# First-pass score tiles issued two at a time, and one ring of three PSUM bank pairs for both passes

### Which function is being tuned?

```python
def block(x):                                    # x: (4, 1024, 128), 16 heads of 64
    x = x + layernorm(attention(layernorm(x)))
    x = x + layernorm(fourier_mix(layernorm(x)))
    return x

def attention(x):
    q = heads(x @ Wq); k, v = heads(x @ Wk), heads(x @ Wv)      # (4, 16, 1024, 64)
    dots = einsum('bhid,bhjd->bhij', q, k) * 64 ** -0.5
    dots = dots + rel_bias(rel_emb)                              # by bucket of j - i
    attn = softmax(dots, axis=-1)
    return merge(einsum('bhij,bhjd->bhid', attn, v)) @ Wo + bo
```

### Which lines change?

The order string of TensorE now has first-pass tiles in six adjacent pairs (`11`) and four alone, of 16 in a period; before, all 16 stood alone. All score tiles of both passes take the three bank pairs `pre`, `st[0]`, `st[1]` in turn, in the order of TensorE's work; a tile waits for the row maximum or the exponential of the tile three places earlier. The orders of ScalarE and VectorE and the offsets are new as well. The target of a small memset (`gate`) has eight columns in place of two.

```diff
-PE_ORDER = 'V1221qVV1q221VVV12V12V21mVV12V1v221v21Vt21Vy12t21yVV1m2q21Vq'
-PE_FIRST = {'V': -11, '1': 10, '2': 0, 'q': 6, 'm': 1, 'v': 2, 't': -2, 'y': -2}
-ACT_ORDER = 'EHHEqEqHHEEHHEHEHEHEvHEvEHHtEEHtHEHEqHEq'
-ACT_FIRST = {'E': -1, 'H': -2, 'q': 6, 'v': 2, 't': -2}
-DVE_ORDER = 'NRqRNNRqGRqNNRRNGRNRmNRNGRNvRNvRNNRyRNRNyGmRNq'
-DVE_FIRST = {'N': -1, 'R': 9, 'q': 5, 'G': -3, 'm': 1, 'v': 2, 'y': -2}
+PE_ORDER = 'V11q22qVV12q22VV11V2V2m2V11VV11vV2221v211VVtV11y21tV2y12m2qV'
+PE_FIRST = {'V': -11, '1': 11, 'q': 5, '2': 0, 'm': 1, 'v': 2, 't': -2, 'y': -2}
+ACT_ORDER = 'qHHqEEHqHEEEHHHEEHEHvHEEEvHHEtHHtEEHHqEE'
+ACT_FIRST = {'q': 5, 'H': -2, 'E': 0, 'v': 2, 't': -2}
+DVE_ORDER = 'NRqRqNRNqRNGqNNRRNGNmNRRRRNvNNRGNvRRRyRNRNyGmN'
+DVE_FIRST = {'N': -1, 'R': 10, 'q': 4, 'G': -3, 'm': 1, 'v': 2, 'y': -2}
...
+USERS = [turn for turn in turns(PE_ORDER, PE_FIRST) if turn[0] in '12']
+USE = {turn: place for place, turn in enumerate(USERS)}
...
+            def scores(turn):
+                return (pre, st[0], st[1])[USE[turn] % 3]
+
+            def pe_scores_free(pe, turn):
+                if USE[turn] >= 3:
+                    what, a = USERS[USE[turn] - 3]
+                    pe.wait_ge(rowmax_done if what == '1' else exp_done, a + 1)
...
-                wait(pe, rowmax_done, a)
+                pe_scores_free(pe, ('1', a))
+                dst = scores(('1', a))
...
-                    last = nc.tensor.matmul(pre[:, 512 * half:512 * half + 512], high[rows, u % 4, 128 * tile:128 * tile + 128],
+                    last = nc.tensor.matmul(dst[:, 512 * half:512 * half + 512], high[rows, u % 4, 128 * tile:128 * tile + 128],
...
-                wait(pe, exp_done, a - 1)
-                dst = st[tile % 2]
+                pe_scores_free(pe, ('2', a))
+                dst = scores(('2', a))
...
-                nc.scalar.activation(P32[:, a % RING, :], st[a % 2][:, :], ACT.Exp).then_inc(exp_done, 1)
+                nc.scalar.activation(P32[:, a % RING, :], scores(('2', a))[:, :], ACT.Exp).then_inc(exp_done, 1)
```

More of the change, by code:

```diff
@@ L154, in build @@
         mcol = sb("mcol", [128, 2, NT], f32)
-        gate = sb("gate", [128, 2], f32)
+        gate = sb("gate", [128, 8], f32)
         mrow = sb("mrow", [NT, 128], f16)
@@ L688, in dve_rowmax @@
                 dve.wait_ge(pre_done, a + 1)
-                nc.vector.memset(gate[:, a % 2:a % 2 + 1], 0.0)
-                nc.vector.tensor_tensor_reduce(out=pre[:, :], in0=pre[:, :], in1=toep[:, u % 4, 128 * tile:128 * tile + N],
+                nc.vector.memset(gate[:, a % 8:a % 8 + 1], 0.0)
+                banks = scores(('1', a))
+                nc.vector.tensor_tensor_reduce(out=banks[:, :], in0=banks[:, :], in1=toep[:, u % 4, 128 * tile:128 * tile + N],
                                                scale=1.0, scalar=-3.0e38, op0=ALU.add, op1=ALU.max,
@@ L700, in dve_near @@
                 dve.wait_ge(st_done, a + 1)
-                nc.vector.tensor_tensor(st[a % 2][:, lo:hi], st[a % 2][:, lo:hi], near[:, u % 4, lo - first:hi - first],
+                banks = scores(('2', a))
+                nc.vector.tensor_tensor(banks[:, lo:hi], banks[:, lo:hi], near[:, u % 4, lo - first:hi - first],
                                         ALU.add).then_inc(near_done, 1)
```

### What does the profiler show before the change?

The page is one execution under the profiler, slowest core; times in us unless marked ns, Lnnn a source line. Parts: engine busy times, 40 slices in busy tenths (PEclk is TensorE's granted clock), DMA queues, the critical chain, the costliest instruction groups (busy, mean ns, idle before and its releaser), DMA issues.

```text
span 1431.0 us, 42182 instructions
## 1 busy us (share of the span) xinstructions
PE 1322.6 (92%) x17558; PEld 830.6 (58%) x17558; DVE 1164.5 (81%) x3004; ACT 1169.3 (82%) x1375; POOL 1118.3 (78%) x569
## 2 busy tenths in 40 slices
PE   5269999999999999999999999999999999999834
PEld 2015666666666666666666666666666666666634
DVE  6478888888888888888888888888888888888376
ACT  3049888888888888888988888888898888989644
POOL 6029888888888888888888888888888888889823
PEclk9999999999999999999999999999999999999967
DMA  5433322223333332222333333222223333320202
GB/s 157 114 85 86 82 65 78 66 56 86 87 86 86 86 82 69 78 68 53 83 86 86 86 86 86 75 72 71 57 73 86 86 86 87 86 81 8 60 1 60
DMA packets 66080, 109.79 MB, mean 77 GB/s; under 512 B 10881, under 2 KB 28929, under 8 KB 65729
## 3 DMA queue, kind: packets, MB, share of 16 engines
q1 hardware_dynamic: 65888, 107.10, 28.1%
HBM read 53.35 MB, written 3.24 MB: 40 GB/s over the span
## 4 chain that ended last, share of the span: by engine, by line
PE 85%; POOL 4%; issue 3%; DVE 2%; ACT 2%; DMA 1%; SPq 0%; POOLq 0%; DVEq 0%; ACTq 0%
PE st L573 30%; PE pre L559 11%; PE pv L588 9%; PE pv L590 9%; PE pv L589 8%; PE aux L608 7%; PE aux L636 5%; PE aux L619 3%; POOL PP L679 3%; PE aux L629 2%; PE aux L597 1%; POOL ys L480 0%; DMA q<-mrow 0%; ACT ys L460 0%; ACT P L644 0%
## 5 line engine op out<-in xcount | busy, mean ns | idle before, releaser
L679 POOL TENSOR_TENSOR PP<-P,PP 128x1024 f16<-128x1024 f32 x512 | 1077.0, 2136 | 231.0 <-ACT PP L652 230.8
L690 DVE CUSTOM_DVE_ANT_0 pre<-pre,toep 128x1024 f32<-128x1024 f32 x512 | 633.1, 1237 | 71.0 <-issue 64.6
L644 ACT ACTIVATE P<-st 128x1024 f32<-128x1024 f32 x512 | 515.1, 1021 | 49.7 <-DVE st L701 48.9
L652 ACT ACTIVATE PP<-P 128x1024 f16<-128x1024 f32 x512 | 526.5, 1056 | 4.2
L573 PE MATMUL st<-q,k 128*128 128x512 f16 x2048 | 512.7, 381 | 3.0 <-ACT P L644 2.3
L588 PE MATMUL pv<-V,PP 128*128 128x65 f16 x4096 | 414.6, 193 | 4.6 <-POOL PP L679 3.2
L590 PE MATMUL pv<-V,PP 128*128 128x65 f16 x4096 | 412.4, 195 | 1.6 <-issue 1.6
L589 PE MATMUL pv<-V,PP 128*128 128x64 f16 x4096 | 413.5, 193 | 0.0
L588 PEld LDWEIGHTS pv<-V,PP 128*128 128x128 f16 x4096 | 378.4, 99 | 54.1 <-issue 30.2
L589 PEld LDWEIGHTS pv<-V,PP 128*128 128x128 f16 x4096 | 379.7, 97 | 19.1
L590 PEld LDWEIGHTS pv<-V,PP 128*128 128x128 f16 x4096 | 380.1, 97 | 0.0
(11 more groups left out here) (98 smaller groups left out, 972.3 us busy)
## 6 DMA issues: line engine op xcount, KB each, us to landing
toep<-brow_d SPq DMA_DIRECT2D x64, 480.0 KB, 4.5
q<-hiT SPq DMA_DIRECT2D x128, 128.0 KB, 2.6
k<-hiT SPq DMA_DIRECT2D x128, 128.0 KB, 2.4
near<-erow_d SPq DMA_DIRECT2D x64, 154.0 KB, 3.5
q<-loT SPq DMA_DIRECT2D x64, 128.0 KB, 2.5
k<-loT SPq DMA_DIRECT2D x64, 128.0 KB, 2.4
k<-far_d SPq DMA_DIRECT2D x64, 64.0 KB, 2.1
PP<-L_attn_x SPq DMA_DIRECT2D x4, 512.0 KB, 7.2
```

The source lines that it names most:

```text
L644: nc.scalar.activation(P32[:, a % RING, :], st[a % 2][:, :], ACT.Exp).then_inc(exp_done, 1)
L652: nc.scalar.activation(PP[:, u % 2, j, 0, :], P32[:, a % RING, :], ACT.Copy).then_inc(ph_done, 1)
L679: nc.gpsimd.tensor_tensor(PP[:, u % 2, j, 1, :], P32[:, a % RING, :], PP[:, u % 2, j, 0, :], ALU.subtract).then_inc(lo_done, 1)
L690: nc.vector.tensor_tensor_reduce(out=pre[:, :], in0=pre[:, :], in1=toep[:, u % 4, 128 * tile:128 * tile + N], scale=1.0, scalar=-3.0e38, o ...
```

### How fast was the old version?

| | |
|---|---|
| median time | 1433.13 us |
| profiled execution, its time | 1432.77 us |
| its span in the profile | 1431.0 us |
| TensorE matmul busy | 1322.6 us (92%) |
| VectorE busy | 1164.5 us (81%) |
| ScalarE busy | 1169.3 us (82%) |
| GpSimd busy | 1118.3 us (78%) |
| TensorE's share of the chain that ended last | 85% |

### What was predicted before the run?

The prediction took TensorE's own stream to bound the steady stretch. Six switches saved per period, 41 us over 32 periods, gave 1392 us without waits; 10 us for waits made it 1402 us, 1388 to 1426 in 8 of 10 cases.

### Did it help?

The edit saved 2.4% of the run time.

The kernel after the change takes 1399.05 us in the median (1396.68 to 1399.76); the kernel before takes 1433.15 us (1433.1 to 1433.34) in the same comparison. The ratio is 0.9759, with a 95% interval of 0.9742 to 0.9776: 34.1 us faster.

A forecast was written before the change was run, and what follows sets the result against it.

The forecast's parts named there:

- TensorE alone sets the steady time: Steady stretch: TensorE's matmuls fill 300.00 of 300.00 us, so only time taken off its own stream shortens it.
- six switches less in each period: TensorE's stream: six of ten groups per 16-tile period become pairs, saving 6 x 0.215 = 1.3 us of 39.56 us.
- a lone first-pass tile costs 0.43 us: TensorE's chain: 0.32 us for the tile plus 0.11 on the second pass behind it; about 0.215 is streaming.
- a second tile right behind pays no switch: First-pass pairs on TensorE: two tiles in a row pay the 0.215 us of entering and leaving row groups once.
- weights aren't loaded ahead at a switch: Entering and leaving TensorE's row groups: about 0.11 us on either side in which weights aren't loaded ahead.
- the prediction's sum: TensorE over 32 periods: 1.3 us saved in each, 41 us in all, giving 1392 us if nothing else waits.
- The 10 us taken off for waits: Steady stretch: part of the saving lost to waits for free bank pairs, taken as 10 us.
- The waits that the prediction feared in the steady stretch: TensorE waiting for bank pairs, where two pairs stand close or three second-pass tiles precede a first-pass one.
- the few tenths that were named: Size of the feared bank waits in the steady stretch: a few tenths of a microsecond per period.
- The prediction's strongest rival: TensorE pairs save nothing, shared ring adds half a microsecond per period: near 1449 us; slower by over 0.2% had 0.13.

### Why was the prediction right?

The prediction was 1402 us, 1388 to 1426, faster with a chance of 0.80. Measured were 1399.05 us.

*What bounds the kernel.* The prediction held that TensorE alone sets the steady time. It did: from 600 to 900 us it is busy 299.85 of 300 us after the change, 300.00 before.

*The main cause: six switches less in each period.* The prediction read from the chain of waits that a lone first-pass tile costs 0.43 us, of which half is streaming and half is the price of entering and leaving the row groups, and that a second tile right behind pays no switch. This is shown. The second tile takes 0.22 us in the chain of the changed kernel, the period falls from 39.56 to 38.36 us, and over 32 periods that is 38 us. With all six pairs taken apart, the shared ring of banks and the other engines' orders kept, the kernel took 1435.55 us, no faster than before, and the period was 39.53 us: 1.17 of the 1.20 us are the adjacency. With three pairs taken apart it took 1418.52 us, about half way. With the first pass taken out of the row groups but every order kept, it took 1433.73 us, as before the change. And in the kernel before, the first pass taken out of the row groups cost 7 us, not the 110 us that two matmuls side by side would save if switching were free.

*What fills the price of a switch.* The Trainium skill, "TensorEngine Tiling (Array Packing)", Key Properties, says that changing the tiling mode, not just the tile, drains the TensorE. It gives no price for that; the traces put about 0.215 us on going in and out together. Whether a drain or weight loads that can't go ahead of the switch fill that time is not told apart here. The prediction's words, that weights aren't loaded ahead at a switch, fit the trace (the loads start with the tile's own matmuls at 711.72) but were not tested by themselves.

*The size.* Without waits the prediction's sum was 6 x 0.215 us in each of 32 periods, 41 us. One pair of the six saves only half of its switch: its second tile waits for ScalarE's exponential to free its bank pair, and its weight loads start 0.32 us after the first tile's. That is 0.11 us a period, 3.5 us in all, and leaves about 38 us of the sum. The measured period gives 32 x 1.20 = 38.4 us. Two smaller differences work against each other in it: one lone tile takes 0.39 us in place of 0.32, and an output projection that is not behind a tile takes 0.89 us, where it took 1.03 in the kernel before:

```profile
709.62 1.03 PE aux L636 x8
```

*The 10 us taken off for waits.* The prediction took 10 us off, for waits in the steady stretch. The real loss is 41 - 34 = 7 us. Half of it is that one pair. The rest comes at the end, which the prediction did not look at, so that its allowance came out near is in part luck. The last transpose of row maxima, in the kernel before and in the kernel after:

```profile
1327.24 0.27 PE L597 MATMUL aux<-identity,mcol 128*8 128x128 f32 x1
```

```profile
1289.75 0.27 PE L610 MATMUL aux<-identity,mcol 128*8 128x128 f32 x1
```

It is 37.5 us earlier, but the span ends only 1431.0 - 1397.1 = 33.9 us earlier: 3.6 us are given back behind it. The chains of both kernels go from there over ScalarE's and GpSimd's last work on the tiles to the last values products. These begin 26.2 us behind the transpose in the kernel before and 28.3 us in the kernel after, 2.1 us later. Then comes the clock: the same 75 values matmuls, in the kernel before and in the kernel after (span of the stretch, busy time of TensorE and of its weight loads first; the granted clock is third from the end):

```profile
1353.40:1356.20 2.80, 2.50 (x75) 2.38 (x75) 0.21 (x2) 0.00 (x0) 0.00 (x0) 1.00 1.06 290
```

```profile
1318.00:1322.40 4.40, 4.29 (x75) 4.13 (x75) 0.06 (x1) 0.00 (x0) 0.00 (x0) 0.50 0.93 255
```

They take 4.29 us at a granted clock of 0.50 (1.2 GHz) where they took 2.50 us at 1.00 (2.4 GHz): 1.8 us more. Behind them 0.3 us is won back. TensorE had been busy for 8.65 of the 13 us before this in the kernel after, and for 8.86 of the 12 us in the kernel before, where the clock stayed. Why it fell in the one and not in the other, and why GpSimd's last work ends 2.1 us later behind the transpose with the new orders, was not tested; only one execution of each kernel was profiled. The waits that the prediction feared in the steady stretch, where pairs stand close or three second-pass tiles precede a first-pass one, are the 0.11 us of that pair and the 0.07 us of the lone tile, under the few tenths that were named.

*The way to the other side.* The prediction's strongest rival was that the second tile's weight loads stay exposed, so that a pair saves nothing, while the ring adds half a microsecond of waits a period. The first half did not happen in five pairs of six; it does happen in the sixth, and there the saving is halved, not lost. The other half, that the ring costs time, did not happen with the new orders; with the old orders and the ring the kernel took 1559.87 us.

### What carries over to other kernels?

In this kernel small contractions put side by side in row groups pay a price each time that TensorE goes from full-array matmuls to them and back. Look for it in the chain, as the tile's own length and the extra on the group behind it, and lay several such tiles in a row before counting on the packing. To put two in a row, both need free PSUM banks at once, so the buffers and every engine's order have to be changed together: here the shared ring with the old orders made the kernel 8.8% slower than before, and the new orders with the old banks 32% (one execution). Take the pairs apart again to see whether it was adjacency that paid.

### What was not expected of the hardware?

A lone tile of two 64-row matmuls over 512 columns in the row groups costs TensorE nearly what two full 128-row matmuls one after the other do: 0.32 + 0.11 us against 0.43, and only 7 us over 512 tiles in the kernel before.

Within a pair the second tile's weight loads, for the same row groups, go in beside the first tile's matmuls: in three pairs of six, four loads within 0.11 us, and then 0.22 us for the second tile. In two more the second tile's loads come 0.21 us after the first's, and it still costs 0.22 us; only in the sixth, where they come 0.32 us after, is something lost.
